# One pair of heads in every second step, groups of matmuls at other steps, and the affine part of the first MLP rows on GpSimd

### What does this kernel compute?

```python
def _layer(x, wqkv, qs, ksc, wo, lg, lb, w1, b1, w2, b2):
    h = shift_token(x)                     # second half of the features, one token later
    q, k, v = split(h @ wqkv, 3)
    q, k = l2norm(q) * qs, l2norm(k) * ksc
    q, k = rotary_xpos(q, k)
    o = local_attention(q, k, v)           # window of 256, own and previous keys, softmax
    x = x + o @ wo
    h = shift_token(x)
    h = (h - mean) / sqrt(var + 1e-05) * lg + lb
    a, g = split(h @ w1 + b1, 2)
    return x + (a * gelu(g)) @ w2 + b2
```

### What was edited?

- Weighted values of one pair in every second step, where before two pairs were done together in every fourth; the transposed probabilities keep 4 places and not 8.
- Most of the groups of ORDER stand one to three steps elsewhere.
- In the last sequence, statistics and normalisation for the MLP come eight to ten steps sooner; GpSimd then multiplies and adds scale and shift, from rows that two transfers bring.
- The MLP's first transposes go to the four accumulator banks; ScalarE copies the high part and VectorE subtracts for the low part, with no affine step.
- GpSimd's product with the cosines goes to a tile of its own before the sum; `inverse`, `oT`, `scales` and `low` have their own memory.

```diff
-    ORDER = [(0, "Tq1"), (1, "q2"), (2, "v2"), (3, "Tk1"), (5, "k2"), (7, "q3"), (8, "Tq2"), (9, "k3"),
-             (11, "Tk2"), (11, "v3"), (14, "Ti0"), (16, "Tq3"), (18, "Tk3"), (19, "o0"), (21, "Ti1"),
-             (22, "Th0'"), (22, "Th1'"), (24, "Th2'"), (25, "Th3'"), (27, "q0'"), (27, "o1"), (29, "k0'"),
-             (30, "Ti2"), (31, "Tq0'"), (33, "q1'"), (33, "v0'"), (35, "Ti3"), (36, "Tk0'"), (36, "k1'"),
-             (40, "v1'"), (41, "o2"), (41, "o3")]
+    ORDER = [(0, "Tq1"), (1, "q2"), (3, "v2"), (3, "Tk1"), (5, "k2"), (6, "Tq2"), (7, "q3"), (9, "k3"),
+             (10, "Tk2"), (10, "v3"), (13, "Ti0"), (16, "Tq3"), (18, "Tk3"), (18, "o0"), (21, "Ti1"),
+             (22, "Th0'"), (22, "Th1'"), (24, "Th2'"), (24, "Th3'"), (26, "q0'"), (27, "o1"), (29, "k0'"),
+             (30, "Ti2"), (31, "Tq0'"), (33, "q1'"), (34, "Ti3"), (35, "v0'"), (35, "Tk0'"), (36, "k1'"),
+             (37, "v1'"), (41, "o2"), (41, "o3")]
...
-    STATS_AHEAD, NORMALISE_AHEAD = {21: 0, 23: 1, 25: 2, 27: 3}, {33: 0, 35: 1, 37: 2, 39: 3}
+    STATS_AHEAD, NORMALISE_AHEAD = {13: 0, 15: 1, 17: 2, 19: 3}, {23: 0, 25: 1, 28: 2, 31: 3}
...
-                    pool.tensor_tensor(turned[:, j % 2, m, :].rearrange("p (h d) -> p h d", d=DH),
+                    pool.tensor_tensor(rot_cos[:, m, :].rearrange("p (h d) -> p h d", d=DH),
...
-                    pool.tensor_tensor(turned[:, j % 2, m, :], turned[:, j % 2, m, :], rot_sin[:, m, :], ALU.add)\
+                    pool.tensor_tensor(turned[:, j % 2, m, :], rot_cos[:, m, :], rot_sin[:, m, :], ALU.add)\
...
+                    pool.wait_ge(affine_ahead, 32)
+                    for j in range(J):
+                        pool.wait_ge(ahead_normal, j + 1)
+                        pool.tensor_tensor(next_normal[:, j, :], next_normal[:, j, :], ahead_rows[0], ALU.mult)\
+                            .then_inc(ahead_scaled, 1)
+                        pool.wait_ge(ahead_scaled, j + 1)
+                        pool.tensor_tensor(next_normal[:, j, :], next_normal[:, j, :], ahead_rows[1], ALU.add)
...
-                    if LAG_PV < t - 2 <= ITEMS + LAG_PV and t % 4 == 0:
-                        weighted_values(n, t - LAG_PV - 3)
+                    if LAG_PV < t <= ITEMS + LAG_PV and t % 2 == 0:
                         weighted_values(n, t - LAG_PV - 1)
...
+            def first_transposes():
+
+                for t in range(2):
+                    for k in (2 * t, 2 * t + 1):
+                        for j in range(J):
+                            mm = pe.transpose(acc[k][:, j * P:(j + 1) * P], hn[:, j, k * P:(k + 1) * P], ident[:, :])
+                    mm.then_inc(slot_done, 1)
...
-                    act.activation(hT_hi[:, k, :], bank[pair_of(0, k // 2) + k % 2][:, :], ACT.Identity,
-                                   bias=b_col[:, k:k + 1], scale=g_col[:, k:k + 1]).then_inc(hT_hi_done, 1)
+                    act.activation(hT_hi[:, k, :], acc[k][:, :], ACT.Copy).then_inc(hT_hi_done, 1)
...
+            def first_transposed_lo():
+
+                for k in range(K):
+                    dve.wait_ge(hT_hi_done, k + 1)
+                    dve.tensor_tensor(hT_lo[:, k, :], acc[k][:, :], hT_hi[:, k, :].bitcast(FP32), ALU.subtract)\
+                       .then_inc(hT_lo_done, 1)
```

More of the change, by code:

```diff
@@ L755, in local_attention_block @@
         cleared_after_block(nc, ctx, semaphores)
-        early = sb("early", [P, 16 * KEYS])
+        early = sb("early", [P, 12 * KEYS])
         w_raw = [shared["stage"][:, m * K * D:(m + 1) * K * D].rearrange("p (k n) -> p k n", k=K) for m in range(2)]
         w_raw += [early[:, m * K * D:(m + 1) * K * D].rearrange("p (k n) -> p k n", k=K) for m in range(2)]
-        score, prob = (early[:, a * 4 * KEYS:(a + 1) * 4 * KEYS].rearrange("p (i n) -> p i n", i=4) for a in range(2))
-        probT = early[:, 8 * KEYS:16 * KEYS].rearrange("p (i n) -> p i n", i=8)
-        scales = early[:, 2 * K * D:2 * K * D + 4 * DH].rearrange("p (i d) -> p i d", i=4)
+        score, prob, probT = (early[:, a * 4 * KEYS:(a + 1) * 4 * KEYS].rearrange("p (i n) -> p i n", i=4) for a in range(3))
         w_hi, w_lo = sb("w_hi", [P, 4, K, D], F32R), sb("w_lo", [P, 4, K, D], F32R)
         next_normal, rows_prev = shared["normal"], shared["rows_prev"]
-        stats, moments, narrow = sb("stats", [P, J, 2, 6]), sb("moments", [P, J, 2]), sb("narrow", [P, J + 4])
-        rstd, low = narrow[:, 0:J], narrow[:, J:J + 4]
-        tab = sb("tab", [P, 4, J, DH])
+        stats, moments, rstd = sb("stats", [P, J, 2, 6]), sb("moments", [P, J, 2]), sb("rstd", [P, J])
+        tab, scales = sb("tab", [P, 4, J, DH]), sb("scales", [P, 4, DH])
         mask = sb("mask", [P, KEYS])
@@ L773, in local_attention_block @@
         hT_hi, hT_lo = sb("hT_hi", [P, K, S], F32R), sb("hT_lo", [P, K, S], F32R)
-        raw, square, rot_sin = (shared["stage"][:, a * 2 * D:(a + 1) * 2 * D].rearrange("p (m d) -> p m d", m=2)
-                                for a in range(3))
+        raw, square, rot_cos, rot_sin = (shared["stage"][:, a * 2 * D:(a + 1) * 2 * D].rearrange("p (m d) -> p m d", m=2)
+                                         for a in range(4))
         sumsq, rnorm = sb("sumsq", [P, 2, 2 * HEADS]), sb("rnorm", [P, J, 2 * HEADS])
         turned = shared["normal"][:, :, :].rearrange("p (j m) d -> p j m d", j=2)
+        ahead_rows = [shared["stage"][:, (6 + i) * D:(7 + i) * D] for i in range(2)]
         qT_hi, qT_lo = sb("qT_hi", [P, K, S], F32R), sb("qT_lo", [P, K, S], F32R)
@@ L780, in local_attention_block @@
         v = sb("v", [P, J, D])
-        total, reciprocal, inverse = sb("total", [P, 2, HEADS]), sb("reciprocal", [P, 2, HEADS]), shared["stage"][:, 6 * D:7 * D]
-        inverseT, oT = sb("inverseT", [P, D]), shared["stage"][:, 7 * D:8 * D]
+        low = sb("low", [P, 4])
+        total, reciprocal, inverse = sb("total", [P, 2, HEADS]), sb("reciprocal", [P, 2, HEADS]), sb("inverse", [P, D])
+        inverseT, oT = sb("inverseT", [P, D]), sb("oT", [P, D])
         oT_hi, oT_lo = sb("oT_hi", [P, 2, K, P], F32R), sb("oT_lo", [P, 2, K, P], F32R)
@@ L795, in local_attention_block @@
         rows_ahead, weights_ahead, w_q_hi_done = sem("rows_ahead"), sem("weights_ahead"), sem("w_q_hi_done")
+        affine_ahead, ahead_normal, ahead_scaled = sem("affine_ahead"), sem("ahead_normal"), sem("ahead_scaled")
         stats_done, moments_done, var_done, rstd_done = sem("stats_done"), sem("moments_done"), sem("var_done"), sem("rstd_done")
@@ L858, in load_for_next_block @@
                 sp.wait_ge(k_scaled, NS * J)
+                for i, vec in enumerate((ln_g, ln_b)):
+                    sp.dma_start(ahead_rows[i], vec[layer:layer + 1, :].to_broadcast([P, D])).then_inc(affine_ahead, 16)
                 for c in range(2):
@@ L1028, in weighted_values @@
                                        v[:, q + 1 - blocks + b, (2 * m + e) * DH:(2 * m + e + 1) * DH],
-                                       probT[:, (i + e) % 8, b * P:(b + 1) * P], start=(b == 0), stop=(b == blocks - 1))
+                                       probT[:, (i + e) % 4, b * P:(b + 1) * P], start=(b == 0), stop=(b == blocks - 1))
                 if m == K - 1:
@@ L1098, in copied_probs @@
                 act.wait_ge(t_done, n * ITEMS + (i + 5))
-                act.activation(probT[:, i % 8, 0:N], t_bank[i % 2][:, 0:N], ACT.Copy).then_inc(probT_done[i % 2], 1)
+                act.activation(probT[:, i % 4, 0:N], t_bank[i % 2][:, 0:N], ACT.Copy).then_inc(probT_done[i % 2], 1)
             def step(n, p, after):
@@ L1176, in copied_probs @@
                 dve.wait_ge(t_done, n * ITEMS + (i + 5))
-                dve.tensor_copy(probT[:, i % 8, 0:N], t_bank[i % 2][:, 0:N]).then_inc(probT_done[i % 2], 1)
+                dve.tensor_copy(probT[:, i % 4, 0:N], t_bank[i % 2][:, 0:N]).then_inc(probT_done[i % 2], 1)
             def stats_for_next_block(j):
@@ L1195, in normalise_for_next_block @@
                 dve.tensor_scalar(next_normal[:, j, H:D], rows_prev[:, j, :], moments[:, j, 0:1], rstd[:, j:j + 1],
-                                  ALU.subtract, ALU.mult)
+                                  ALU.subtract, ALU.mult).then_inc(ahead_normal, 1)
             def inverted(n, q):
@@ L1311, in mlp_block @@
         hn = shared["normal"]
-        hT_first = hn[:, :, :].rearrange("p j d -> p (j d)").rearrange("p (k t) -> p k t", k=K)
         hT_later = shared["stage"][:, 0:K * S].rearrange("p (k t) -> p k t", k=K)
@@ L1322, in mlp_block @@
         w1_part, w2_part, w1_ready, w2_ready = sem("w1_part"), sem("w2_part"), sem("w1_ready"), sem("w2_ready")
-        ahead_in, first_full = sem("ahead_in"), sem("first_full")
+        ahead_in = sem("ahead_in")
         stats_done, moments_done, var_done, rstd_done = sem("stats_done"), sem("moments_done"), sem("var_done"), sem("rstd_done")
@@ L1445, in _ @@
         def _(pe):
+            def first_transposes():
[4 more added lines that the diff above has]
```

(19 more changed lines are left out.)

### What does the profiler show before the change?

How to read it: one execution, slowest core, us unless ns; L and a number is a source line. 1 busy time by engine, 2 the same in 40 slices (tenths; PEclk the granted TensorE clock), 3 DMA queues, 4 the chain that set the end, 5 groups by cost and what they waited for, 6 DMA issues and landing times. The chain is left out here.

```text
span 3364.5 us, 51350 instructions
## 1 busy us (share of the span) xinstructions
PE 3248.3 (97%) x18976; PEld 2597.7 (77%) x18976; DVE 1679.3 (50%) x3698; ACT 1257.5 (37%) x3137; POOL 991.5 (29%) x851
## 2 busy tenths in 40 slices
PE   7999988999999989999999989999999999999998
PEld 5777767777777778888888767777777788888887
DVE  4566656666666643333323176666666433333331
ACT  4454555555555411111111155555554111111111
POOL 2121215444444481000000054444443811011110
PEclk9999998999999999999999999999999899999999
DMA  2211121000000130000000010000002311111100
GB/s 91 74 43 53 65 89 49 26 26 29 26 26 26 54 107 32 32 32 32 32 32 29 36 48 29 26 26 26 26 26 61 100 32 32 32 32 32 32 13 13
DMA packets 105954, 136.97 MB, mean 41 GB/s; under 512 B 21995, under 2 KB 50651, under 8 KB 105709
## 3 DMA queue, kind: packets, MB, share of 16 engines
q1 hardware_dynamic: 101100, 125.29, 11.2%
q0 software_dynamic: 4608, 8.39, 1.7%
HBM read 83.33 MB, written 50.33 MB: 40 GB/s over the span
## 5 line engine op out<-in xcount | busy, mean ns | idle before, releaser
L21 PE MATMUL up_mlp<-hT_hi_mlp,w_hi_mlp 128*128 128x512 f32 (+1 forms) x1408 | 551.2, 391 | 10.3 <-DVEq L1576 7.5
L1591 DVE SCALAR_TENSOR_TENSOR u_mlp<-up_mlp,b_col_shared,gelu_mlp 128x512 f32<-128x512 f32 (+1 forms) x176 | 132.1, 750 | 855.8 <-ACT gelu_mlp L1524 855.8
L22 PE MATMUL up_mlp<-hT_lo_mlp,w_hi_mlp 128*128 128x512 f32 (+1 forms) x1408 | 550.2, 391 | 0.0
L23 PE MATMUL up_mlp<-hT_hi_mlp,w_lo_mlp 128*128 128x512 f32 (+1 forms) x1408 | 550.0, 391 | 0.0
L1524 ACT ACTIVATE gelu_mlp<-up_mlp,b_col_shared 128x512 f32<-128x512 f32 (+1 forms) x176 | 121.3, 689 | 1010.9 <-PE up_mlp L23 1010.8
L1093 ACT ACTIVATE early_att<-early_att,narrow_att 128x384 f32<-128x384 f32 (+2 forms) x512 | 272.9, 533 | 265.7 <-DVE narrow_att L1170 199.3
L21 PE MATMUL gen_att<-w_hi_att,hT_hi_att 128*128 128x512 f32 x768 | 316.8, 413 | 7.7 <-DVE hT_lo_att L1138 3.5
L1170 DVE CUSTOM_DVE_ANT_0 early_att<-s_bank_att,mask_att,rnorm_att 128x384 f32<-128x384 f32 (+2 forms) x512 | 244.2, 514 | 148.5 <-PE s_bank_att L1001 147.5
L21 PEld LDWEIGHTS up_mlp<-hT_hi_mlp,w_hi_mlp 128*128 128x128 f32 (+1 forms) x1408 | 261.0, 185 | 72.6 <-DVEq L1576 8.3
L23 PEld LDWEIGHTS up_mlp<-hT_hi_mlp,w_lo_mlp 128*128 128x128 f32 (+1 forms) x1408 | 261.1, 185 | 60.2
L22 PEld LDWEIGHTS up_mlp<-hT_lo_mlp,w_hi_mlp 128*128 128x128 f32 (+1 forms) x1408 | 261.2, 185 | 59.6
(11 more groups left out here) (181 smaller groups left out, 6175.5 us busy)
## 6 DMA issues: line engine op xcount, KB each, us to landing
stage_shared<-in_L_ffn_w_dram SPq DMA_DIRECT2D x60, 256.0 KB, 3.5
x_cross<-in_x_dram SPq DMA_DIRECT2D x8, 1024.0 KB, 5.6
out_dram<-x_cross SPq DMA_DIRECT2D x32, 256.0 KB, 2.3
z<-z_cross SPq DMA_DIRECT2D x32, 256.0 KB, 2.0
rows_shared<-z SPq DMA_DIRECT2D x8, 1024.0 KB, 5.7
z_att<-z SPq DMA_DIRECT2D x8, 1024.0 KB, 5.5
y<-rows_shared SPq DMA_DIRECT2D x32, 256.0 KB, 2.0
y<-z_att SPq DMA_DIRECT2D x32, 256.0 KB, 2.0
```

Of the source, the lines that this page charges most:

```text
L21: pe.matmul(out, lhs_hi, rhs_hi, start=first, stop=False)
L22: pe.matmul(out, lhs_hi, rhs_lo, start=False, stop=False)
L23: return pe.matmul(out, lhs_lo, rhs_hi, start=False, stop=last)
L1591: dve.scalar_tensor_tensor(out=u[0:r, :], in0=bank[pair_of(p, place(c, last))][0:r, :], scalar=b1_col[0:r, 0, c:c + 1], in1=gelu[0:r, :], ...
```

### How long did it take before?

| | |
|---|---|
| median of 3 runs | 3361.63 us (3360.28 to 3362.03) |
| profiled execution, its own time | 3366.27 us |
| its span | 3364.5 us |
| PE busy | 3248.3 us (97%) |
| DVE busy | 1679.3 us (50%) |
| ACT busy | 1257.5 us (37%) |
| POOL busy | 991.5 us (29%) |
| mean granted clock of TensorE | 0.99 |

### What was predicted before the run?

TensorE was taken to bound both changed stages. From 3361.6 us, 15 us more for finer weighted values and 10 us less at the two MLP starts gave 3366.6, stated as 3366 us, range 3353 to 3378 us.

### Faster or slower?

Change in run time: -0.21%.

| | before | after |
|---|---|---|
| median | 3362.83 us (11 runs) | 3356.26 us (11 runs) |
| ratio after/before, 95% interval | | 0.9979 (0.9971 to 0.9987) |
| span of the profiled execution | 3364.5 us | 3354.5 us |
| PE busy | 3248.3 us | 3258.4 us |
| POOL busy | 991.5 us | 1011.0 us |

The change makes the kernel 0.2% faster, 6.6 us by the medians. The measured time lies inside the stated range of 3353 to 3378 us, but the likeliest time was forecast 3.2 us above the kernel before (4.4 us above the 3361.63 us that the forecast started from), so the sign was wrong. The profiled execution of before is one of the slower ones (3366.27 us against the median of 3362.83), so the two spans differ by 10.0 us and the medians by 6.6.

A forecast was written before the change was run, and what follows sets the result against it.

The forecast's parts named there:

- the sign: Whole kernel: forecast slower, 3361.6 to 3366 us; chances 0.38 slower, 0.42 within 0.2%, 0.2 faster by over 0.2%.
- 15 us more in attention: Weighted values in both attention blocks: 128 more visits cost 19 us, less 4 us swallowed by TensorE's idle time.
- 10 us less at the two MLP starts: Start of both MLP blocks: dense matmuls follow the transposes at once, since VectorE only subtracts; 5 us less at each.
- The moved groups should change next to nothing: Steady attention: TensorE is busy 79.19 of 80 us, so new places of the groups hardly alter the time.
- 4 us in 16 sequences: Attention: TensorE's idle time, about 0.8 us in 80 us, swallows 4 us of the visits' 19 us.
- way to the other side: Attention: even spacing removes waits for VectorE and mostly hides visit prices; 3 of 19 us stay, 3354 us; faster by over 0.2%: 0.2.
- The price of a visit, 0.15 us: Weighted values in attention: each visit has a fixed price of about 0.15 us, with 8 visits per sequence becoming 16.
- The MLP start: Start of each MLP block: fourth part of the rows at about 7 us instead of 12.4 us, 5 us less.
- GpSimd's affine work lies off the path, and VectorE's only changes its steps: Last sequence of attention: GpSimd's scale and shift and VectorE's earlier statistics and normalisation add no time.

### Why was the prediction wrong?

The forecast was 15 us more in attention, 10 us less at the two MLP starts, 3366 us in all (the sum, 3366.6, rounds to 3367). The kernel took 3356.26 us, faster by 0.2%: 4.4 us more in attention and 14.0 us less at the MLP starts, by the two profiles.

**The main cause of the gain** is the new start of the MLP blocks. The two starts are 6.1 and 7.9 us shorter, 14.0 us in all, and attention gives back only 4.4 us of it. With the two attention edits alone (the finer visits and the moved groups), and the old MLP start, the kernel was not faster but 0.09% slower (3367.4 us against 3364.48, interval 0.00 to 0.19%); with the new start and its work in the last sequence alone it was 0.11% faster (3359.55 us). In the new start the transposes go to the accumulator banks, scale and shift are already in the rows, ScalarE copies the high part, and VectorE only subtracts. Three things changed by it, and no run takes them one by one. In the first MLP block the four affine copies took 3.2 of VectorE's 9.1 us, which the forecast named. The four subtractions took 5.7 us with two operands in SBUF, beside a busy GpSimd, and take 2.8 us now that one operand is in PSUM; the forecast did not see this half. And the first dense matmul, which the forecast had waiting for VectorE's data, waited for VectorE to give back the PSUM banks of the transposes.

**"The moved groups should change next to nothing": this is the step that failed, and it carries the sign.** The forecast looked at the order of the groups only as a sum of TensorE's work, and let about 0.25 us of its 0.8 us of waits per sequence be swallowed (4 us in 16 sequences). With one pair in every second step alone the kernel took 3380.89 us, 16.4 us more than before, close to the 15 us of the forecast. With the groups at their new places as well it took 3367.4 us, 13.5 us less. The waits account for it: TensorE waited for VectorE 0.86 us in each sequence with the finer visits alone (0.55 and 0.31 us), and not at all once the groups had moved, and the sequence fell from 83.1 to 82.3 us. With the groups moved alone the kernel was 10.4 us slower than before (3374.59 us) and kept 0.87 us of waits. So the places take the waits away only beside the finer visits. A likely reason, argued and not shown by itself, is that a visit of one pair gives TensorE some work in steps 12 to 15, where few groups stand, and where two pairs at once stood ahead of them.

The forecast's own way to the other side, 3354 us, came near the time but not by its reasons: it let the even spacing of the visits remove the waits and hide most of a visit's price, and the visits alone removed none, while their price stayed in full.

**The price of a visit, 0.15 us, was right.** By the starts in the timeline, the weighted values took 9.08 us of TensorE per sequence before and 10.30 us after: 1.22 us for 8 visits more, 0.15 us each. The Trainium skill, "TensorEngine Tiling (Array Packing)", under Key Properties, says that a change of tiling mode drains TensorE. The weighted values are the matmuls on 64 columns (128*64 in the profile) among others on 128, which is in line with the trace; no run here separates that drain from other costs at such a seam.

**The MLP start was right in its direction and in a part of its mechanism, and too small in size:** 5 us each, and 6.1 and 7.9 us in the profiles (5.6 and 5.7 us against the kernel with only the attention edits). The forecast put the fourth part of the rows at 7 us after the first transpose, with nine matmuls at the lower clock, 0.43 us apart; it came at 5.8 us in both blocks, with matmuls 0.23 us apart, because TensorE went from its transposes to the dense work with a pause of at most 0.3 us and was granted the full clock. That the clock was not the cost of the old start is shown by 16 filling transposes in it: the clock rose from 0.50 to 0.96 and more in the second MLP block, TensorE still waited for VectorE, and the time was 3365.16 us against 3364.48.

**"GpSimd's affine work lies off the path, and VectorE's only changes its steps" was wrong.** The last sequence of an attention block took 111.7 us with the attention edits alone, and 114.2 and 114.4 us in the full change: 5 us of the kernel. Single pieces move by 1 to 2 us with the clock, but TensorE's waits say the same. In such a sequence they were 1.7 us with the attention edits alone, 3.4 us before, and 4.6 and 4.8 us in the full change; here from 2493 to 2603 us (what waited for what, us in total, times, longest):

```profile
PE s_bank_att L1010 <- DVE low_att L1178: 2.3, 5, 0.6
PE gen_att L988 <- DVE inverse_att L1211: 1.5, 1, 1.5
PE o_bank_att L1036 <- DVE early_att L1185: 1.0, 2, 0.7
```

This timeline of VectorE in the full change shows one way by which they grow:

```profile
1160.40 1.37 DVE L1201 TENSOR_SCALAR normal_shared<-rows_shared,moments_att,rstd_att 128x256 f32<-128x256 f32 x1
1161.69 0.40 DVE L1203 TENSOR_SCALAR normal_shared<-rows_prev_shared,moments_att,rstd_att 128x256 f32<-128x256 f32 x1
...
1162.35 1.39 DVE L1211 COPY inverse_att<-reciprocal_att 128x512 f32<-128x512 f32 x1
```

GpSimd in the same stretch:

```profile
1159.84 1.77 POOL L953 TENSOR_TENSOR normal_shared<-normal_shared,stage_shared 128x512 f32<-128x512 f32 x1
1162.17 1.29 POOL L950 TENSOR_TENSOR normal_shared<-normal_shared,stage_shared 128x512 f32<-128x512 f32 x1 [0.56 <-DVE normal_shared L1203]
```

The same kind of normalisation takes 0.40 us with GpSimd idle, and 1.37 us when it begins during GpSimd's operation; it ends within 0.2 us of that operation's end (1161.77 and 1161.61). The copy for `inverse` takes 0.43 us with GpSimd idle and 1.39 us here. The Trainium skill, "SBUF — State Buffer", under Who interferes with whom, says that a VectorE operation in a 2-port mode, which `tensor_scalar` and copies can enter, contends with GpSimd, and that the one that issues second blocks until the first is done; these rows agree. The wait for `inverse` was 1.5 us here and 0.6 us with the attention edits alone. The rest of the waits comes from VectorE's earlier work or from GpSimd; no run parts the two. With statistics and normalisation back at their old, later steps the waits were no shorter in sum (3.7 and 4.8 us), the last sequences took 114.9 and 116.1 us, and the kernel 3360.5 us, 3 us more than the full change by the ratios, with intervals that overlap.

The sum as it came out, from the two profiles. In a steady sequence the visits cost 1.22 us more, the waits fall by 0.79 us, and transposes other than those of probabilities take 0.17 us less: 0.3 us more in all, 3.5 us in the twelve steady sequences. The last sequences take 2.2 us more, the starts of the attention blocks 1.3 us less (of the size by which such pieces vary), and the MLP starts 14.0 us less. That is 9.6 us less, of 10.0 us between the spans and 6.6 us between the medians.

### What carries over to other kernels?

On an engine that is 99% busy, the last per cent is still worth reading row by row: list its waits in one period and what work stands ahead of each, since moving independent work there can win more than any price of an extra switch. Two such edits can each lose clearly alone (16.4 and 10.4 us here) and almost nothing together (2.9 us), so try them together before one is dropped. Work handed to an idle GpSimd is free only if VectorE has nothing critical at the same moment: an operation of 0.40 us took 1.37 us here, and TensorE's waits in the last sequence rose from 1.7 to over 4.5 us.

### What was unexpected in the hardware?

- A VectorE operation that overlaps one of GpSimd can be stretched to two to four times its length: `tensor_scalar` from SBUF 0.40 to 1.37 us, and in the old MLP starts the subtraction of two SBUF tensors from 0.69 to 1.63 us and more (2.84 us once). The new start subtracts from PSUM, and its four subtractions take 0.69 us each on average while GpSimd is busy 3.9 of 4 us beside them. So about half of what VectorE saves at the MLP start (2.9 of 6.1 us in block 0) goes with the operand's place and not with the operation left out; no run has the one without the other.
- With 16 filling transposes behind the first ones TensorE's granted clock was 0.96 and 1.00 in the second MLP start, where without them it stayed at 0.50. In the first MLP start it was 0.93 for 4 us and then 0.64.
- In the new MLP start of block 1 nothing waits for the rows any more. GpSimd's split of the first weights ends at 2610.79, TensorE's own transposes end at 2610.78, and the first dense matmul begins at 2610.88: the next limit there is one of these two, or both.
